# x3 turned by VectorE in 32x32 blocks instead of by TensorE, and four k of x3 times q moved ahead, in a four-layer fp32 kernel

**Profiler page.** How to read it: one execution, slowest core, us unless ns; L and a number is a source line. 1 busy time by engine, 2 the same in 40 slices (tenths; PEclk the granted TensorE clock), 3 DMA queues, 4 the chain that set the end, 5 groups by cost and what they waited for, 6 DMA issues and landing times.

```text
span 719.9 us, 11308 instructions
## 1 busy us (share of the span) xinstructions
PE 709.4 (99%) x3688; PEld 618.3 (86%) x3688; DVE 380.8 (53%) x783; ACT 250.1 (35%) x363; POOL 0.8 (0%) x7
## 2 busy tenths in 40 slices
PE   5999999999999999999999999999999999999998
PEld 5999999888888888888888888888888888888887
DVE  6531225846555555555555656555555555655555
ACT  5321115614142323343333433242434242424234
POOL 0000000000000000000000000000000000000000
PEclk9999999999999999999999999999999999999999
DMA  9310146587787878686868787888877778888794
GB/s 327 107 60 29 59 147 205 194 275 264 249 278 241 287 226 295 224 302 220 297 222 296 236 282 249 265 264 256 253 265 261 261 255 275 255 266 257 231 338 187
DMA packets 96125, 170.21 MB, mean 236 GB/s; under 512 B 9714, under 2 KB 22258, under 8 KB 96114
## 3 DMA queue, kind: packets, MB, share of 16 engines
q1 hardware_dynamic: 96114, 170.08, 71.3%
HBM read 161.66 MB, written 8.39 MB: 236 GB/s over the span
## 4 chain that ended last, share of the span: by engine, by line
PE 96%; DVE 3%; DMA 1%; ACT 0%; issue 0%; SPq 0%; DVEq 0%
PE d_base L898 24%; PE c L863 22%; PE d_m L907 16%; PE r L789 7%; PE r L838 6%; PE c L789 5%; PE r L829 4%; PE c L879 3%; PE d_base L789 2%; PE r L892 2%; PE c L877 1%; DVE q_lo L500 1%; PE c L898 1%; DMA m_raw<-in_m2ext 1%; PE r L874 1%; PE r L907 1%
## 5 line engine op out<-in xcount | busy, mean ns | idle before, releaser
L423 ACT ACTIVATE sign<-mask_in 128x1024 fp32r<-128x1024 int32 x124 | 129.4, 1057 | 225.3 <-DMA mask_in<-in_mask 225.3
L898 PE MATMUL d_base<-q_hi,x3t 128*128 128x512 f32 (+1 forms) x496 | 195.7, 398 | 0.0
L863 PE MATMUL c<-pv_hi,yt 128*128 128x456 f32 (+1 forms) x512 | 182.3, 389 | 0.0
L907 PE MATMUL d_m<-sign,x3t 128*128 128x512 f32 x480 | 149.2, 392 | 0.0
L593 DVE TENSOR_SCALAR sign<-mask_in 128x1024 fp32r<-128x1024 int32 x124 | 84.2, 690 | 120.7 <-DMA mask_in<-in_mask 120.1
L863 PEld LDWEIGHTS c<-pv_hi,yt 128*128 128x128 f32 x512 | 96.2, 188 | 20.5
L898 PEld LDWEIGHTS d_base<-q_hi,x3t 128*128 128x128 f32 x496 | 92.7, 188 | 19.0 <-DVE out_sb L689 3.7
L907 PEld LDWEIGHTS d_m<-sign,x3t 128*128 128x128 f32 x480 | 90.1, 188 | 20.2
L863 PE MATMUL c<-pv_lo,yt 128*128 128x512 f32 (+1 forms) x256 | 97.6, 381 | 0.0
L898 PE MATMUL d_base<-q_lo,x3t 128*128 128x512 f32 (+1 forms) x248 | 96.4, 389 | 0.0
L689 DVE SCALAR_TENSOR_TENSOR out_sb<-d_m,coeff_sb,out_sb 64x512 f32<-64x512 f32 x120 | 90.0, 750 | 5.3
(11 more groups left out here) (124 smaller groups left out, 742.3 us busy)
## 6 DMA issues: line engine op xcount, KB each, us to landing
mask_in<-in_mask SPq DMA_DIRECT2D x248, 512.0 KB, 5.5
x_in<-in_x SPq DMA_DIRECT2D x16, 512.0 KB, 5.5
out_x<-out_sb SPq DMA_DIRECT2D x30, 256.0 KB, 5.4
m_raw<-in_m2ext SPq DMA_DIRECT2D x8, 580.0 KB, 8.4
q_raw<-in_w3t SPq DMA_DIRECT2D x8, 512.0 KB, 5.7
last_mask<-in_mask SPq DMA_DIRECT2D x8, 512.0 KB, 8.4
a_raw<-in_labelers SPq DMA_DIRECT2D x30, 128.0 KB, 2.1
m_raw<-in_w SPq DMA_DIRECT2D x7, 512.0 KB, 3.5
```

The costliest lines, as they stand in the source:

```text
L423: nc.scalar.activation(sign[:, s % RING, :, :], mask_in[:, s % RING, :, :], ACT.Copy, scale=2.0, bias=-1.0).then_inc(sign_odd, 1)
L863: ins = mm(c_ps[h][:, 0:n_cols], yt[:, k, a, :], b[:, k, cols], start=(k == 0 and n == 0), stop=False)
L898: ins = mm(ps, x3t[:, k, a:a + 2, :].rearrange("p b n -> p (b n)"), b[:, k, cols], start=(k == 0 and n == 0), stop=(k == KT - 1 and n == 2))
L907: ins = mm(ps[:, :], x3t[:, k, 2 * b:2 * b + 2, :].rearrange("p l n -> p (l n)"), signs[:, b, :], start=(k == 0), stop=(k == KT - 1))
```

**Starting point.**

| what | value |
|---|---|
| time, median of 3 runs | 722.27 us (722.19 to 722.51) |
| the profiled execution's own time, and its span | 721.71 us, 719.9 us |
| TensorE (PE) busy | 709.4 us (99%) |
| VectorE (DVE), ScalarE (ACT) busy | 380.8 us (53%), 250.1 us (35%) |
| granted TensorE clock, in tenths of full | 9 in all 40 slices |
| DMA | 170.21 MB, mean 236 GB/s |
| chain that ended last | PE 96%, DVE 3%, DMA 1% |
| x3t subtractions of VectorE, 128x512 (L500) | x64, 683 ns each |
| x3t roundings of ScalarE, 128x512 (L367) | x32, 598 ns each |
| y subtractions of VectorE, 128x512 (L500) | x32, 692 ns each |
| additions of the mask's part, 64x512 (L689) | x120, 750 ns each |

**Task.**

```python
x = x + _L0_cond_ref(x, itok_B_0_2, L0_cond_W, L0_cond_lora_A, L0_cond_lora_B_w)
x = x + _L1_cond_ref(x, L1_cond_weights, itok_B_0_15)
x = x + _L2_cond_ref(x, itok_B_0_7, L2_cond_W, L2_cond_Wr, L2_cond_A, L2_cond_B)
x = x + _L3_cond_ref(x, L3_cond_W, L3_cond_b, condB_coeff, mask_Bx4096x4096_ik1)

def _L3_cond_ref(hidden_states, W, b, coeff, mask):
    output = jnp.einsum('bsi,oi->bso', hidden_states, W) + b
    sign = (2 * mask - 1).astype(hidden_states.dtype)
    diff = jnp.einsum('bsi,bio->bso', hidden_states, sign)
    return output + diff * coeff[:, None, None]
```

**Change tried.** The four TensorE transposes of each half of x3 are gone, and so is ScalarE's copy to `x3n`. VectorE turns the half straight out of PSUM in 32x32 blocks into `x3b`. Each block row then lies on the wrong 32 partitions for most blocks, so sixteen copies of 32 partitions x 128 elements put the blocks into place in `x3_raw`, eight on VectorE (`j` 0 and 1) and eight on ScalarE (`j` 2 and 3). `x3_raw` lies on the bytes of slots 0 to 3 of the six slots of `x3t` and holds values in slots 0 and 3; the subtraction into slots 4 and 5 therefore comes first, and the one that overwrites slots 0 and 3 waits for it. In VectorE's order the turn of half 1 comes after both y subtractions, which come after the additions of the pair before. `NV` goes from 256 to 264, so `r0` takes the last 64 columns of x3 and no longer 56. The second group of y goes to `r1` and no longer to `r0`. In the back the x3 times q matmuls of k = 0 to 3 of output half 0 all come ahead of the first sign matmuls of the pair, and they wait only for `d_base` to be read, not for the whole previous output half.

```diff
@@ -50,7 +50,8 @@
     NPV = NEXT + 2 * RL
 
 
-    NV = 256
+    NV = 264
+    BLK = 32
     V0 = NPV - NV
     PX = D - V0
     A0 = PX + E
@@ -88,8 +89,8 @@
 
     q_lo, o_m2 = at("q_lo", [P, KT, D], F32R)
     q_raw, _ = at("q_raw", [P, KT, D], F32, o_m2)
-    x3n, o_x3n = at("x3n", [P, HALF], F32)
-    a_raw, _ = at("a_raw", [P, 2, KT, RL], F32, o_x3n)
+    x3b, o_x3b = at("x3b", [P, HALF], F32)
+    a_raw, _ = at("a_raw", [P, 2, KT, RL], F32, o_x3b)
     gated, _ = at("gated", [P, E, R], F32)
     low, _ = at("low", [P, 4, RL], F32)
     gt_hi, _ = at("gt_hi", [P, P], F32R)
@@ -100,7 +101,8 @@
     q_hi, _ = at("q_hi", [P, KT, D], F32R)
 
 
-    x3t, _ = at("x3t", [P, KT, 6, TOK], F32R)
+    x3t, o = at("x3t", [P, KT, 6, TOK], F32R)
+    x3_raw, _ = at("x3_raw", [P, KT, 6, TOK], F32, o)
     m2_hi, _ = at("m2_hi", [P, KT, NEXT], F32R, o_m2)
     m2_lo, _ = at("m2_lo", [P, KT, NEXT], F32R, o_m2_lo)
     m2_raw, _ = at("m2_raw", [P, KT, NEXT], F32, o_m2_lo)
...
@@ -218,6 +221,12 @@
 
         def y_half(yh):
             return yt[:, 4 * yh:4 * yh + 4]
+
+        def quadrant(h, i, j):
+
+            src = x3b[BLK * i:BLK * i + BLK, :].rearrange("p (k j c) -> p k j c", k=KT // 2, j=4)[:, :, j, :]
+            at_c = BLK * (i % 2)
+            return x3_raw[BLK * j:BLK * j + BLK, 4 * h:4 * h + 4, 3 * (i // 2), at_c:at_c + BLK], src
 
         def in4(ps):
             return ps[:, :].rearrange("p (k n) -> p k n", k=4)
...
@@ -434,27 +444,29 @@
                 w = cuts[c + 1] - cuts[c]
                 hi(bs[:, cuts[c]:cuts[c + 1]], set_ps[0][c][:, 0:w]).then_inc(p_hi_ok, 1)
 
+            def x3_move(t, h):
+                act.wait_ge(x3b_ok, 2 * t + h + 1)
+                for i in range(4):
+                    for j in range(2, 4):
+                        dst, src = quadrant(h, i, j)
+                        ins = nc.scalar.activation(dst, src, ACT.Copy)
+                ins.then_inc(moved_act, 1)
+
             def x3t_hi(t, h):
-                act.wait_ge(x3t_done, 2 * t + h + 1)
-                hi(x3t[:, 4 * h:4 * h + 4, 1:3, :],
-                   r1[:, :].rearrange("p (k b n) -> p k b n", k=4, b=2)).then_inc(x3t_hi_ok, 1)
-
-            def x3_out(t, h):
-                act.wait_ge(x3_done, 2 * t + h + 1)
-                if h == 0:
-                    nc.scalar.activation(x3n[:, :], c_ps[0][:, :], ACT.Copy).then_inc(x3n_ok, 1)
-                else:
-                    act.wait_ge(x3t_done, 2 * t + 1)
-                    nc.scalar.activation(x3n[:, 0:HALF - PX], c_ps[1][:, 0:HALF - PX], ACT.Copy)
-                    nc.scalar.activation(x3n[:, HALF - PX:HALF], r0[:, 0:PX], ACT.Copy).then_inc(x3n_ok, 1)
+                act.wait_ge(moved_dve, 2 * t + h + 1)
+                act.wait_ge(moved_act, 2 * t + h + 1)
+                hi(x3t[:, 4 * h:4 * h + 4, 1:3, :], x3_raw[:, 4 * h:4 * h + 4, 0:4:3, :]).then_inc(x3t_hi_ok, 1)
 
             def iteration(t, back, prefetch):
                 q = t - 1
                 if back:
                     y_hi(t, 0, r2)
+                    y_hi(t, 1, r1)
+                    x3_move(q, 1)
                     x3t_hi(q, 1)
-                    y_hi(t, 1, r0)
                 for s in range(STEPS):
+                    if s == 14:
+                        x3_move(t, 0)
                     if s == 15:
                         x3t_hi(t, 0)
                     if back and s % 2 == 1:
@@ -469,21 +481,17 @@
                     if s == 12:
                         act.wait_ge(gt_done, t + 1)
                         hi(gt_hi[:, :], r2[:, 0:P]).then_inc(gt_hi_ok, 1)
-                    if s == 13:
-                        if prefetch:
-                            act.wait_ge(a_lo_ok, t + 2)
-                        x3_out(t, 0)
                     for k in q_at.get(s, []) if not back else []:
                         q_upper(k)
                     if prefetch and s == 10:
                         a_hi(t + 1)
-                x3_out(t, 1)
 
             iteration(0, False, True)
             with act.Fori(1, PAIRS - 1) as t:
                 iteration(t, True, True)
             iteration(PAIRS - 1, True, False)
 
+            x3_move(PAIRS - 1, 1)
             to_sign(PAIRS - 1, 5)
             x3t_hi(PAIRS - 1, 1)
             to_sign(PAIRS - 1, 7)
...
@@ -617,12 +626,31 @@
                 rows = bs[RL:2 * RL, cuts[c]:cuts[c + 1]]
                 lo(rows, set_ps[0][c][RL:2 * RL, 0:w], rows).then_inc(p_lo_ok, 1)
 
+            def x3_turn(t, h):
+                dve.wait_ge(x3_done, 2 * t + h + 1)
+                if h == 1 or not (isinstance(t, int) and t == 0):
+                    dve.wait_ge(moved_act, 2 * t + h)
+                    dve.wait_ge(moved_dve, 2 * t + h)
+                if h == 0:
+                    nc.vector.transpose(x3b[:, :], c_ps[0][:, :]).then_inc(x3b_ok, 1)
+                else:
+                    nc.vector.transpose(x3b[:, 0:HALF - PX], c_ps[1][:, 0:HALF - PX])
+                    nc.vector.transpose(x3b[:, HALF - PX:HALF], r0[:, 0:PX]).then_inc(x3b_ok, 1)
+
+            def x3_move(t, h):
+                dve.wait_ge(x3b_ok, 2 * t + h + 1)
+                for i in range(4):
+                    for j in range(2):
+                        dst, src = quadrant(h, i, j)
+                        ins = nc.vector.tensor_copy(dst, src)
+                ins.then_inc(moved_dve, 1)
+
             def x3t_lo(t, h):
                 dve.wait_ge(x3t_hi_ok, 2 * t + h + 1)
                 tiles = slice(4 * h, 4 * h + 4)
-                ps = r1[:, :].rearrange("p (k b n) -> p k b n", k=4, b=2)
-                lo(x3t[:, tiles, 0:4:3, :], ps, x3t[:, tiles, 1:3, :])
-                lo(x3t[:, tiles, 4:6, :], ps, x3t[:, tiles, 1:3, :]).then_inc(x3t_lo_ok, 1)
+                lo(x3t[:, tiles, 4:6, :], x3_raw[:, tiles, 0:4:3, :], x3t[:, tiles, 1:3, :]).then_inc(x3t_copy, 1)
+                dve.wait_ge(x3t_copy, 2 * t + h + 1)
+                lo(x3t[:, tiles, 0:4:3, :], x3_raw[:, tiles, 0:4:3, :], x3t[:, tiles, 1:3, :]).then_inc(x3t_lo_ok, 1)
 
             def pick_low(t):
 
...
@@ -699,7 +727,9 @@
                 q = t - 1
                 if back:
                     y_lo(t, 0, r2)
-                    y_lo(t, 1, r0)
+                    y_lo(t, 1, r1)
+                    x3_turn(q, 1)
+                    x3_move(q, 1)
                     x3t_lo(q, 1)
                 for s in range(STEPS):
                     if back and s % 2 == 0:
@@ -721,6 +751,10 @@
                         lo(gt_lo[:, :], r2[:, 0:P], gt_hi[:, :]).then_inc(gt_lo_ok, 1)
                     if prefetch and s == 13:
                         make_g(t + 1)
+                    if s == 13:
+                        x3_turn(t, 0)
+                    if s == 14:
+                        x3_move(t, 0)
                     if s == 15:
                         x3t_lo(t, 0)
                     for k in q_at.get(s, []) if not back else []:
@@ -832,6 +868,8 @@
             def v_step(t, k):
 
                 if k == 0:
+                    if not (isinstance(t, int) and t == 0):
+                        pe.wait_ge(x3b_ok, 2 * t)
                     pe.wait_ge(y_lo_ok, 2 * t + 2)
                     pe.wait_ge(a_lo_ok, t + 1)
                 for n, (a, b) in enumerate(((0, pv_hi), (0, pv_lo), (1, pv_hi))):
@@ -842,8 +880,6 @@
 
             def low_turn(t):
                 pe.wait_ge(low_ok, 2 * t + 2)
-                if not (isinstance(t, int) and t == 0):
-                    pe.wait_ge(x3t_lo_ok, 2 * t)
                 nc.tensor.transpose(r1[:, 0:P], low[:, :, :].rearrange("p c r -> p (c r)"), ident[:, :])\
                     .then_inc(low_t_done, 1)
 
@@ -884,14 +920,6 @@
                 nc.tensor.transpose(r2[:, 0:P], gated[:, :, :].rearrange("p e r -> p (e r)"), ident[:, :])\
                     .then_inc(gt_done, 1)
 
-            def turn_x3(t, h):
-                pe.wait_ge(x3n_ok, 2 * t + h + 1)
-                if h == 1:
-                    pe.wait_ge(x3t_lo_ok, 2 * t + 1)
-                for k in range(4):
-                    ins = nc.tensor.transpose(r1[:, P * k:P * k + P], x3n[:, P * k:P * k + P], ident[:, :])
-                ins.then_inc(x3t_done, 1)
-
             def m3_step(k, ps, cols):
 
                 for n, (a, b) in enumerate(((1, q_hi), (1, q_lo), (4, q_hi))):
@@ -903,7 +931,7 @@
 
                 for b, ps in enumerate(banks[1:]):
                     if to_r0 and b == 1:
-                        pe.wait_ge(x3n_ok, 2 * PAIRS)
+                        pe.wait_ge(x3b_ok, 2 * PAIRS)
                     ins = mm(ps[:, :], x3t[:, k, 2 * b:2 * b + 2, :].rearrange("p l n -> p (l n)"), signs[:, b, :],
                              start=(k == 0), stop=(k == KT - 1))
                 ins.then_inc(slice_used, 1)
@@ -926,13 +955,22 @@
 
                 h, k = s // KT, s % KT
                 cols = slice(HALF * h, HALF * h + HALF)
-                if s == 0 and banks is back_ps:
-                    pe.wait_ge(out_ok, 2 * q + 1)
```

(51 more changed lines are left out.)

**Effect.** The edit cost 1.8% of the run time.

The changed kernel takes 735.3 us (median of 4 runs, 734.32 to 736.73) against 722.39 us before: 1.0184 times as long, with a 95% interval of 1.0171 to 1.0196. It is slower by 13 us, where 714.0 us were forecast. The profiled execution has a span of 733.1 us against 719.9 us before.

A forecast was written before the change was run, and what follows sets the result against it. TensorE, busy for 99% of the span, was taken to bound the kernel. 722.3 - 14.8 (transposes) + 4.5 (charge for pairs) + 2.5 (last pair) = 714.5 us; the forecast was 714.0 us, range 708.5 to 721.0.

The forecast's parts named there:

- What the transposes were worth: Transposes taken from TensorE: 0.93 us gained in each of 15 pairs, about 14.8 us with the two single groups.
- The price of the copies: Small copies placing a half of x3: 0.17 us per 128-column copy, 1.4 us for eight on each engine.
- The charge for a pair: TensorE against the second half of x3, ready near 408.3, wanted near 408.5: 0.3 us a pair, 4.5 us.
- my chain: VectorE's additions, y subtractions, turn, copies, rounding and subtractions for the second half of x3: ready near 408.3.
- The end: Last pair, where no v matmuls cover the chain of x3's second half: TensorE waits some 2.5 us.
- The way to the other side: Copies of 0.3 us each or a doubled turn: every pair waits over 1 us at k = 4, about 725 us.
- The turn itself: VectorE's turn of a half of x3 out of PSUM: estimated 0.8 us, like its other PSUM reads.

**Why the kernel became slower, and the prediction wrong.**

**The main cause.** The sixteen small copies that put each half's 32x32 blocks into place make the chain from full PSUM to turned x3 too long for TensorE to cover. With one large copy of as many bytes on each engine instead of eight, which leaves the blocks out of place and changes nothing else, the kernel took 709.65 us instead of 735.3, which is 12.6 us faster than before the change. A copy of 32 partitions x 128 elements took 0.31 us on ScalarE and 0.22 us on VectorE; one of 64 x 512, eight times the data, took 0.63 and 0.42 us. The copies act twice in each pair. For the first half of x3 (half 0) they keep VectorE from the additions of the pair before, so its turn of the second half (half 1) began 5.30 us after the start of the last matmul of x3 instead of 3.93 us. For half 1 they add 2.54 - 0.63 = 1.9 us more, so the half was ready 10.8 us after that matmul instead of 7.5. TensorE then waited 0.48 us for it at k = 4, the first matmul that reads it, in nearly every pair. In eight pairs its v matmuls waited too, 4.3 us in all, for the turn to have read `r0`, the PSUM bank that they write and that held the last 64 columns of x3. From start to start of the matmuls, set side by side with the kernel of large copies, the place at k = 4 cost each of pairs 3 to 14 some 0.74 us and the first v matmul 0.2 to 0.9 us (0.48 on average), which is all of the 1.22 us by which those pairs differ.

The Trainium skill says of this, in "VectorE: DVE Perf Modes", section "The TRN2 errata — SBUF-src ops pay a fixed extra latency per instruction", that "a single large tile pays it once; many small tiles pay it per-tile". The trace agrees: 2.54 us for eight copies on ScalarE against 0.63 us for one, and 1.83 against 0.42 us on VectorE.

**What the transposes were worth: right, and a little low.** I reckoned 0.93 us a pair for the two groups of transposes taken from TensorE. With the large copies and no wait left, pairs took 36.18 us against 37.27 before, 1.09 us less, of which 0.06 us came with the four early k alone. Over the loop's 14 pairs it was 13.8 us less, as the first of them still had a wait.

**The price of the copies: the term of the sum that was mis-sized.** I estimated 0.17 us for a 128-element copy on either engine, 1.4 us for eight. For ScalarE I took it from two copies out of PSUM of which the second started 0.44 us after a first one that ran 0.55 us. The copies between two SBUF tiles did not overlap: 0.32 us from one start to the next, 2.54 us for eight. VectorE's eight took 1.83 us. The second of those two ScalarE copies warned of it: 56 columns took 0.21 us where 456 took 0.55, and a straight line through the two gives 0.27 us for 128 columns (an estimate), not 0.17.

**The charge for a pair: too low for a second reason.** I let the copies of half 0 delay VectorE's additions by 0.4 us. They ended 3.6 us after the pair's first y matmul on average in pairs 3 to 14, where they had ended 2.3 us after it before the change, so 1.3 us later; with the large copies it was 2.4 us. VectorE's copies alone are 1.4 us longer than one large copy. In a pair from the middle of the run, half 1 was to be ready 8.6 us after the first y matmul and was ready after 10.6: the late additions put 1.2 us on my chain and the copies behind the turn 1.1 us. (The parts of that chain add up to 8.3 us, not 8.6, and my sum to 714.5 us, where I forecast 714.0.) I charged 0.3 us a pair; pairs 3 to 14 took 1.22 us more than without the small copies (37.40 against 36.18), and the first two pairs of the loop 4.7 us more together. So the gain of 13.8 us became a loss of 5.5 us over the loop's 14 pairs.

**What I left out of VectorE's queue.** Its copies of half 0 stand behind the conversion of a mask, for which VectorE waited 0.5 to 1.2 us in pairs 3 to 14; in the same pair of the middle they began 1.4 us after ScalarE's. With the large copies it waited about as long there (0.56 to 1.26 us) and TensorE did not wait, so the wait for the mask alone does not hold up TensorE; it comes on top of the small copies. How much of the loss would go if the copies stood ahead of that conversion, no run shows.

**The first pair of the loop: no term in the sum.** There TensorE has only the 16 y matmuls between the front of the pair before and the first matmul that reads half 0, and it waited 3.04 us. The pair took 39.49 us, 2.2 us more than before, and 3.0 of the 3.3 us by which it exceeds a pair without waits (36.18 us) are this wait. With one large copy on each engine the wait was 1.19 us.

**The end: 2.5 us reckoned, 8.1 us lost.** In the last pair no front work stands between the early matmuls and k = 4. I saw that wait but sized it from the same short chain, and left out three things. TensorE waited 0.68 us for half 0, since the last pair has no y matmuls to stand in between. It waited 1.25 us for `r0` in the first sign step, since the turn that reads `r0` stood behind 3.8 us of additions. It waited 3.75 us at k = 4, and then its granted clock was 0.50 (1.2 GHz) from 716 to 718 us; the ten matmuls of two steps took 3.87 us there (715.53 to 719.40), against 2.29 us for ten of the same shapes with the clock at 1.00 (711.46 to 713.75 in the kernel whose last pair turned before it added), 1.6 us lost. With the last pair's turn put ahead of the additions the whole kernel took 731.2 us, 4.1 us less, and in its trace the clock stayed at 1.00 there.

**The lead: harmless and needed.** The lead is the four early k of x3 times q. Moved alone, with TensorE still turning x3, they made 721.6 us of 722.2 us. Without them the changed kernel took 754.8 us, a part of it through the clock: its trace has eight stretches at 0.50, some 14 us lost by an estimate. The early matmuls cover the additions that VectorE does late; they cannot cover the chain to k = 4, because the same matmuls stand before k = 4 either way.

**The way to the other side** was named in the prediction: copies of 0.3 us, a wait of over 1 us in every pair at k = 4, 725 us. The copies cost that on ScalarE; the wait was 0.48 us at k = 4 and the rest stood at `r0`. Even that time was 10 us short, as it left the end and the first pairs where they were.

**What stays open.** Why the granted clock fell behind some waits and not behind others (below) was not found. Whether the copies could be spread or moved ahead of the mask's conversion, so that the kernel gains with its blocks in place, was not tried.

**What to carry to other kernels.**

Work taken from the bottleneck engine is a gain only if the engines that take it over deliver in time: count the whole queue ahead of the result on each of them, waits for transfers included, each instruction at the price of its own shape and memories, and compare it with the work that the bottleneck has left until it needs the result. A rearrangement in many small pieces is priced by the instruction: 128 KB moved by eight copies cost ScalarE four times what one copy did. Look at the first and the last iteration by themselves; what the steady loop covers stands open there, and a wait of some us can be followed by matmuls at half the clock.

**What the runs showed of the hardware.**

- ScalarE copies between SBUF tiles, 32 partitions x 128 elements: 307 ns each and 0.32 us from start to start. Its copies out of PSUM in the kernel before started 0.11 us before the one ahead had ended (0.44 us after the start of one of 0.55 us). I had not expected that difference. The source in SBUF is not all of it: ScalarE's mask conversions of 128x1024, also between SBUF tiles, ran 1.05 us each and started 0.95 us apart.
- VectorE turned 128x512 fp32 elements in 32x32 blocks, out of PSUM, in 0.72 us, about what its 128x512 subtraction takes (0.69 us). The turn itself was priced right.
- The granted clock stayed at 1.00 around a wait of 1.43 us (last pair turned before it adds) and went down to 0.50 behind waits of 3.75 us (changed kernel) and of 1.84 us (one large copy on both engines). In the changed kernel it was 1.00 again from 720 us on, with TensorE busy without a gap since 714.24.
- The length of the wait just before does not tell whether the clock falls. In the same place, pair 1, it stayed at 1.00 behind 3.04 us (changed kernel) and fell to 0.50 by the end of a wait of 3.08 us (one large copy on VectorE), where the matmuls came at half speed until 150.3 us. Without the lead it fell behind waits of 1.89 and 1.98 us and stayed at 1.00 behind one of 2.22 us.
